# Self-attention and the last phase ordered by tables of times, with a second buffer for the keys' stacks

## The edit

Lists by a table, one batch per period.

Each function that did one operation for several batches is split into one for a single batch. In both phases step, steps and rounds are gone. A table AT gives each operation one number, and every engine's list is its operations sorted by that number plus the batch's index times PERIOD, so that a new batch enters each period. Nothing waits for those times; only the order comes from them. Ks gets a second buffer, which also is filled with zeros and ones in the beginning. Waits are added where batches can now meet in one bank (turn_norm, context_turned, turn_in, kv_product), and phase_last loads and stores batch by batch.

```diff
 def phase_self
-        Ks = sb("Ks", [P, NT, H, P], BF16)
+        Ks = sb2("Ks", [P, NT, H, P], BF16)
...
-        def steps(engine, step):
-            step(None, 0, None, 0, 0, 0)
-            step(0, 0, None, 0, 1, 0)
-            for i in range(0, PAIRS - 1):
-                step(1, i, 0, i, 0, i + 1)
-                step(0, i + 1, 1, i, 1, i + 1)
-            step(1, PAIRS - 1, 0, PAIRS - 1, None, 0)
-            step(None, 0, 1, PAIRS - 1, None, 0)
+        AT = {"qk": 9422, "mt": [13128, 13129], "v": 9430,
+           "s2": [13828, 14089, 14168, 14596, 14647, 14680, 14998, 15033],
+           "st": [10718, 10979, 11449, 11646], "av": [14646, 14997, 15060], "ao": 15343,
+           "s1": [11648, 11831, 12229, 12357, 12562, 12845, 12933, 13036], "back": 15347,
+           "oturn": 15548, "down": 8658, "proj": 16184, "turn": 9176, "mr_act": [12112, 12721],
+           "q1": 8707, "k1": 9001, "ex": [12974, 13133, 13224, 13444, 13723, 14834, 14835, 14836],
+           "so_act": [9597, 11135, 11526, 11863], "oT": 15316, "hq": 8231, "oxT": 15644,
+           "xT": 8411, "qb": 8601, "kb": 8602, "mr_dve": [12412, 12413], "vs": 9315,
+           "qa": [9117, 9332], "kparts": 9761, "h": 6566, "so_dve": [9516, 9762, 10193, 10448],
+           "mx": [10764, 10776, 10777, 10778, 11143, 11494, 11642, 12151], "o": 14336, "x3": 7186,
+           "x4": 14757, "xn": 7632, "mparts": 12300, "qparts": 42967, "rstd": 39268, "xb": 43304}
+        PERIOD = 3700
+
+        def schedule(steps):
+            order = sorted((at + PERIOD * u, at, u) for at in steps for u in range(OWN))
+            for _, at, u in order:
+                steps[at](u)
+
+        def batch(fn, *more):
+            return lambda u: fn(u % 2, u // 2, *more)
...
-            pool.memset(Ks[:, :, :, :], 0.0).then_inc(s_c, 1)
+                pool.memset(Ks[p][:, :, :, :], 0.0).then_inc(s_c, 1)
             pool.memset(zero[:, :], 0.0).then_inc(s_c, 1)
             pool.wait_ge(s_c, PRE)
-            pool.memset(Ks[:, :, :, MR:MR + 3], 1.0).then_inc(s_c, 1)
+            for p in range(2):
+                pool.memset(Ks[p][:, :, :, MR:MR + 3], 1.0).then_inc(s_c, 1)
...
+            schedule({AT["rstd"]: batch(rsqrt), AT["xb"]: batch(residual_bias), AT["qparts"]: batch(q_parts)})
...
+            schedule({AT["down"]: batch(down), AT["turn"]: batch(turn_norm), AT["qk"]: batch(qk), AT["v"]: batch(v),
+                      **{AT["st"][k]: batch(turn_stack, k // 2, k % 2) for k in range(4)},
+                      **{AT["s1"][u]: batch(scores, [u]) for u in range(STEPS)},
+                      AT["mt"][0]: batch(turn_maxima, (0, 1)), AT["mt"][1]: batch(turn_maxima, (2, 3)),
+                      **{AT["s2"][u]: batch(attend, [u]) for u in range(STEPS)},
+                      **{AT["av"][g]: batch(weigh, g) for g in range(STEPS // 2 - 1)},
+                      AT["ao"]: batch(attended), AT["back"]: batch(turn_back), AT["oturn"]: batch(turn_output),
+                      AT["proj"]: batch(project_output)})
...
 def phase_last
-        def rounds(engine, start, round):
-            start(0)
-            for i in range(0, ROUNDS - 1):
-                round(i, True)
-            round(ROUNDS - 1, False)
+        AT = {"ctr": 16471, "cT": 16832, "ckv": 16839, "kvc": 16834, "kmag": 17090, "kln": 17415, "kpow": 17473,
+           "kmax": 17413, "kexp": 18088, "kkeys": 17822, "ksort": 18822, "kchosen": 18823,
+           "kfocus": 18978, "kv": 19460, "stats0": 16569, "rstd": [5263, 11264], "xm": 17155,
+           "turn": [18111, 20115, 21909, 23810], "xT": [17893, 20602, 21292, 23193], "xq": 18112,
+           "qout": 18189, "qmag": 18190, "qln": 18732, "qpow": 18733, "qmax": 18988, "qexp": 19171,
+           "qkeys": 19172, "qsort": 19413, "qchosen": 19638, "qfocus": 19792, "KV": 19414,
+           "yp": 20368, "z": 20752, "rz": 20887, "y": 20888, "xp": 21911, "x5": 21988, "xb": 11758,
+           "stats1": 22280, "xn": 22849, "xM": 23914, "x6": 24551}
+        PERIOD = 1900
...
+        def batch(fn, *more):
+            return lambda u: fn(u % CHAINS, u // CHAINS, *more)
...
+            for u in range(OWN):
+                p, i = u % CHAINS, u // CHAINS
+                if i < ROUNDS - 1:
                     sp.wait_ge(s_ctr[p], i + 1)
-                    load_ctx(p, CHAINS * (i + 1) + p)
-                for p in range(CHAINS):
+                    load_ctx(p, u + CHAINS)
                     sp.wait_ge(s_x5[p], i + 1)
-                    load(p, CHAINS * (i + 1) + p)
-                for p in range(CHAINS):
-                    sp.wait_ge(s_x6[p], i + 1)
-                    store(p, CHAINS * i + p)
...
+                    load(p, u + CHAINS)
+                sp.wait_ge(s_x6[p], i + 1)
+                store(p, u)
```

More of the change, by code:

```diff
@@ L1571, in phase_self @@
         TURNS = 2
-        PRE = 8
+        PRE = 9
         @block.sync
@@ L1695, in output @@
                     act.copy(oT[p][:, 2 * c:2 * c + 2, :], (m0, m1)[c][p][:, :]).then_inc(s_oT[p], 1)
[L1697 to L1723, removed]
+            schedule({AT["hq"]: batch(h_integers), AT["xT"]: batch(turned, 0, m1),
+                      AT["q1"]: batch(lambda p, i: part1(p, i, Qs[p], qf, s_qb, s_p1)),
+                      AT["k1"]: batch(lambda p, i: part1(p, i, Ks[p], kf, s_kb, s_k1)),
+                      **{AT["so_act"][k]: batch(stack_out, k // 2, 2 * (k % 2) + 1, (QS, KS)[k // 2]) for k in range(4)},
+                      AT["mr_act"][0]: batch(maxima_rows, 0), AT["mr_act"][1]: batch(maxima_rows, 2),
+                      **{AT["ex"][u]: batch(exponentials, [u]) for u in range(STEPS)},
+                      AT["oT"]: batch(output), AT["oxT"]: batch(turned, 1, m0)})
         @block.vector
@@ L1854, in result @@
                                   xb[p][:, :, :], ALU.add).then_inc(s_x4[p], 1)
[L1856 to L1894, removed]
@@ L1896, in _ @@
-            steps(dve, step)
+            schedule({AT["h"]: batch(rounded_h), AT["x3"]: batch(residual), AT["xn"]: batch(normed),
+                      AT["qb"]: batch(queries_biased), AT["kb"]: batch(lambda p, i: biased(p, i, kf, m0, s_kp, K.bk, s_kb)),
+                      AT["vs"]: batch(values), AT["qa"][0]: batch(q_again_first), AT["qa"][1]: batch(q_again_second),
+                      AT["kparts"]: batch(k_parts),
+                      **{AT["so_dve"][k]: batch(stack_out, k // 2, 2 * (k % 2), (QS, KS)[k // 2]) for k in range(4)},
+                      **{AT["mx"][u]: batch(maxima, [u]) for u in range(STEPS)},
+                      AT["mparts"]: batch(maxima_parts),
+                      AT["mr_dve"][0]: batch(maxima_rows, 1), AT["mr_dve"][1]: batch(maxima_rows, 3),
+                      AT["o"]: batch(normalised), AT["x4"]: batch(result)})
@@ L1926, in turn_norm @@
                 pe.wait_ge(s_xn[p], 2 * i + 2)
+                if i:
+                    pe.wait_ge(s_x4[p], i)
                 turn(p, m1, xn)
@@ L2043, in project_output @@
                 project(m1, p, K.Wp).then_inc(s_pr[p], 1)
[L2045 to L2086, removed]
@@ L2319, in _, with context_turned_out, context_out, k_logarithm @@
-            rounds(act, start, round)
+            def context_turned_out(p, i):
+                act.wait_ge(s_ctr[p], i + 1)
+                act.copy(cT[p][:, :, :], m0[p][:, 0:ND * V]).then_inc(s_cT[p], 1)
+            def context_out(p, i):
+                act.wait_ge(s_ckv[p], i + 1)
+                act.copy(kvc[p][:, :], m0[p][0:V, :]).then_inc(s_kvc[p], 1)
+            def k_logarithm(p, i):
+                act.wait_ge(s_kf[p], 6 * i + 1)
+                act.activation(kl[p][:, 0, :], kl[p][:, 0, :], ACT.Ln, bias=K.eps[0:V, :]).then_inc(s_kln[p], 1)
@@ new lines, in q_logarithm, with q_power, q_exponential @@
+            def q_logarithm(p, i):
+                act.wait_ge(s_qf[p], 8 * i + 2)
+                act.activation(o[p][:, :, :], o[p][:, :, :], ACT.Ln, bias=K.eps[:, :]).then_inc(s_qln[p], 1)
+            def q_power(p, i):
+                act.wait_ge(s_qln[p], 2 * i + 1)
+                act.activation(o[p][:, :, :], o[p][:, :, :], ACT.Identity,
+                               scale=K.focus[:, :]).then_inc(s_qln[p], 1)
+            def q_exponential(p, i):
+                act.wait_ge(s_qf[p], 8 * i + 3)
+                for t in range(NT):
+                    act.activation(qe[p][:, t, :], o[p][:, t, :], ACT.Exp, bias=qs[p][:, 1, t:t + 1],
+                                   accum_out=qs[p][:, 2, t:t + 1]).then_inc(s_qe[p], 1)
@@ L2321, in _ @@
+            schedule({AT["cT"]: batch(context_turned_out), AT["kvc"]: batch(context_out), AT["kln"]: batch(k_logarithm),
+                      AT["kpow"]: batch(k_power), AT["kexp"]: batch(k_exponential), AT["qout"]: batch(q_out),
+                      AT["qln"]: batch(q_logarithm), AT["qpow"]: batch(q_power), AT["qexp"]: batch(q_exponential),
+                      **{AT["xT"][n]: batch(turned, n) for n in range(TURNS)}})
         @block.vector
```

(124 more changed lines are left out.)

398 lines of the change are left out of this document (106 added, 292 removed).

## What the kernel has to compute

```python
h = _act_fake_quant(jax.nn.silu(gate) * up, clip_down[0])
x = x + jnp.einsum('bsi,hi->bsh', h, _weight_fake_quant(w_down))        # end of the quantised layer
...
attn = jax.nn.softmax(jnp.einsum('bhse,bhte->bhst', q, k) / np.sqrt(HD), axis=-1)   # 16 heads of 16
out = jnp.einsum('bhst,bhte->bhse', attn, v)
x = x + out.transpose(0, 2, 1, 3).reshape(...) @ Wp.T + bp
...
q, k = _focus(q @ Wq.T, f), _focus(k @ Wk.T, f)      # k, v from 77 context rows; softmax of f * log|x|
qh, kh = _topk_sparsify(_to_heads(q)), _topk_sparsify(_to_heads(k))     # keeps 11 of 16 by size
z_inv = jnp.einsum('bnd,bd->bn', qh, kh.mean(axis=1)) + EPS
y = jnp.einsum('bnc,bcd->bnd', qh, jnp.einsum('bnc,bnd->bcd', kh, vh) / n) / z_inv[..., None]
x = x + y.reshape(...) @ Wp.T
...
x = x + jnp.real(jnp.fft.ifft(jnp.einsum('bnd,do->bno', jnp.fft.fft(x), w))) + bias
```

## The kernel as it stood

| | us |
|---|---|
| median of 3 runs (lowest to highest) | 1836.88 (1836.77 to 1840.02) |
| the profiled execution's own time | 1830.78 |
| its span, slowest core | 1829.0 |
| phase_self, from its first down product's inputs to the table of the next phase | 1262 to 1642 |
| first and last of its 8 additions into qf | 1291.0 and 1577.0 |
| phase_last | 1642 to 1829 |

### Profiler output for the unedited kernel

The page is one execution under the profiler, slowest core; times in us unless marked ns, Lnnn a source line. Parts: engine busy times, 40 slices in busy tenths (PEclk is TensorE's granted clock), DMA queues, the critical chain, the costliest instruction groups (busy, mean ns, idle before and its releaser), DMA issues. The chain is left out here.

```text
span 1829.0 us, 31651 instructions; the slowest of 8 cores (1820.8 to 1829.0 us)
## 1 busy us (share of the span) xinstructions
PE 1551.6 (85%) x10022; PEld 1200.7 (66%) x10042; DVE 1243.5 (68%) x3532; ACT 955.3 (52%) x2471; POOL 796.7 (44%) x1670
## 2 busy tenths in 40 slices
PE   5799999999999999999999589994577777756646
PEld 4688888888888888888888344442455555534445
DVE  3467777777777676767764489996566676536795
ACT  2455555555555555556564489994144454424231
POOL 3465656465656565555653367674211111100101
PEclk9899999999999999999999799997699899976777
DMA  5343445332333333332321272222001010000000
GB/s 142 82 143 104 130 95 116 81 101 75 106 82 95 88 89 95 83 102 76 101 55 45 85 215 80 75 67 69 24 7 52 7 52 7 7 24 26 24 23 23
DMA packets 222101, 135.01 MB, mean 74 GB/s; under 512 B 76104, under 2 KB 220656, under 8 KB 221936
## 3 DMA queue, kind: packets, MB, share of 16 engines
q1 hardware_dynamic: 220272, 132.14, 26.5%
q10 hardware_dynamic: 1664, 0.86, 0.2%
HBM read 92.58 MB, written 40.37 MB: 73 GB/s over the span
## 5 line engine op out<-in xcount | busy, mean ns | idle before, releaser
L1007 PE MATMUL a_f<-a_xT,a_Wqgv 128*128 128x256 f32 x768 | 179.3, 383 | 0.0
L1007 PEld LDWEIGHTS a_f<-a_xT,a_Wqgv 128*128 128x128 f32 x768 | 141.4, 191 | 23.1 <-issue 6.3
L449 POOL TENSOR_TENSOR a_rstd<-a_mv,a_lneps 128x4 f32<-128x4 f32 x96 | 19.3, 201 | 313.4 <-DVE a_mv L750 312.4
L742 DVE BATCH_NORM_STATS2 a_stats<-a_x 128x6 f32<-128x256 f32 x384 | 134.1, 412 | 9.0 <-DMA a_x<-in_x 9.0
L488 POOL TENSOR_TENSOR a_Xb<-a_Xb,a_outer 32x14 f32<-32x14 f32 (+6 forms) x448 | 114.3, 255 | 35.1
L484 POOL TENSOR_TENSOR a_outer<-a_Xb,a_Gb 32x14 f32<-32x14 f32 (+6 forms) x448 | 112.2, 250 | 35.3
L1450 PE MATMUL b_g<-b_xT,k_wg 128*128 128x512 bf16 (+1 forms) x372 | 113.5, 384 | 15.4 <-DVE b_h L1410 13.6
L1410 DVE SCALAR_TENSOR_TENSOR b_h<-b_u,b_su,b_si 128x512 f32<-128x512 f32 (+1 forms) x128 | 92.8, 740 | 35.4 <-ACT b_si L1363 30.1
L1397 DVE TENSOR_REDUCE b_parts<-b_h 128x1 f32<-128x1024 f32 x96 | 115.6, 1205 | 0.0
L1450 PE MATMUL b_u<-b_xT,k_wu 128*128 128x512 bf16 (+1 forms) x376 | 113.4, 382 | 0.4
L1325 POOL TENSOR_TENSOR b_h<-b_upp,b_sip 128x512 f32<-128x512 f32 x64 | 81.2, 1270 | 69.9 <-PE b_t L1429 36.9
(11 more groups left out here) (354 smaller groups left out, 4373.3 us busy)
## 6 DMA issues: line engine op xcount, KB each, us to landing
a_x<-in_x SPq DMA_DIRECT2D x64, 256.0 KB, 4.3
a_xT<-in_xT SPq DMA_DIRECT2D x64, 256.0 KB, 5.2
xn_scratch<-a_xno SPq DMA_DIRECT2D x64, 256.0 KB, 2.9
b_x<-xn_scratch SPq DMA_DIRECT2D x32, 512.0 KB, 3.8
a_U_rows<-a_U SPq DMA_DIRECT2D x64, 128.0 KB, 1.8
a_N<-a_N_rows SPq DMA_DIRECT2D x32, 256.0 KB, 3.0
a_M<-a_M_rows SPq DMA_DIRECT2D x32, 256.0 KB, 3.4
h_scratch<-b_h SPq DMA_DIRECT2D x8, 768.0 KB, 6.9
```

What stands on the lines that cost most here:

```text
L742: dve.bn_stats(stats[n][p][:, t, :], x[s][:, t, :]).then_inc(s_st[n], 1)
L1007: last = pe.matmul(bank[:, at:at + T], Wqgv[:, m, k, :], xT[s][:, k, :], start=k == 0, stop=k == ND - 1)
```

## Expected

It took the waiting left by the order of in-order lists, not one full engine, as the bound. Self-attention net -8 us (-12, plus 3.8 for the second Ks) and last phase -21 made -29 on 1836.9: 1808 us, range 1788 to 1830.

## Measured

Run time went down by 4.0%.

The kernel after the change takes 1765.75 us beside 1837.78 us before (medians of four runs each): a ratio of 0.9596, 95% interval 0.9569 to 0.9622. The profiled execution, slowest core against slowest core, went from a span of 1829.0 to 1763.3 us.

A forecast was written before the change was run, and what follows sets the result against it.

The forecast's parts named there:

- TensorE's list is nearly the old step, so the batches come 1 to 2 us closer: Self-attention: sorted by the table, TensorE's period changes little; batches come 1 to 2 us under 40.9, some 12 us over the phase.
- The scores need not wait for the copies of the maxima, 1.8 us a batch: Self-attention: copies of the maxima come sooner, so the scores' wait for them, 1.8 us a batch, goes.
- The turn of xn (the normalised input) keeps its cover and waits about 3 us a batch: Self-attention: the largest wait, about 3 us a batch when steady, keeps the same two score steps as cover.
- The second buffer for the keys' stacks costs 3.8 us at the beginning: Beginning of self-attention: one more memset of 3.5 us ahead of the first rstd, plus 3.8 us with its ones.
- The last phase, -21 us: Last phase: other batches' work fills VectorE's waits, about 17.5 us a period, 35 us for filling and emptying; 166 instead of 187.
- The other side, slower by long chains and an early item that blocks a list: Both phases: pipelines fill as slowly as rounds, last phase gains nothing, self-attention loses; about 1848 us, slower given 0.07.

## Review

### Why the direction was right and the size wrong

The change made the kernel 72 us faster (1837.78 to 1765.75 us, ratio 0.9596). The prediction said 29 us faster, 1808 us with a range of 1788 to 1830, so the time fell out of the range below it. The main cause of the outcome is the order of the engines' lists in both phases. In self-attention it took the spacing of batches from 40.7 to 35.5 us and the phase from 380.2 to 343.8 us; the old lists with five moves made by hand gave 35.7 us. In the last phase the stagger by batch took it from 187.0 to 156.9 us; the new table with the batches in rounds of four again gave 191.8 us. Of the 65.7 us that the profiled spans differ by, 36.4 came from self-attention, which the prediction held to be worth 8, and 30.1 from the last phase, which it held to be worth 21.

- *TensorE's list is nearly the old step, so the batches come 1 to 2 us closer.* This is the step that failed. The first half is true to the eye: the same halves of the same neighbours overlap, and only a few items change places by one or two. The second half does not follow. Five such moves, put by hand into the old step lists with one buffer for the keys' stacks, gave 35.7 us a batch, the same as the whole change (35.5). So these small moves were worth 5 us a batch, not 1 to 2. The prediction read TensorE's list and named two of the five moves, the keys' stacks late and the maxima's copies early. The other three it did not see: the output chain early, the result of the batch before ahead of the fifth maximum, and the queries' last copy ahead of the keys' parts. Each of them changes VectorE's list, two of them TensorE's or ScalarE's too.
- *Pricing each move by the wait that it removes.* That was the prediction's way, and it misleads in both directions. Moving the output chain early, alone, cut TensorE's wait for the normalised output from 6.3 to 1.5 us over four batches and gained nothing (40.5 to 42.1 us a batch), because a wait of 5.2 us for a copy opened at the next place. Moving the keys' stacks late, alone, removed 7.7 us of waits and gained nothing (40.4 to 40.9), with 6.7 us opening. Together each filled the other's gap: 39.3. Adding the earlier maxima gave about 38, the result ahead of the fifth maximum 37.6, and the queries' copy ahead of the keys' parts, with the rounding of h and one of ScalarE's copies moved in the same step, 35.7. My reading, argued from these figures and not tested by itself: the lists of the engines form a ring of waits, and the period gets shorter only when ready work stands at every point where an engine would stop.
- *What the gain consists of, 5.3 us a batch on core 3.* Over four batches the period went from 161.0 to 139.8 us; TensorE's idle time fell from 38.5 to 23.7 us and its busy time from 122.5 to 116.1. So 3.7 us a batch are waits and 1.6 us are the same work at a higher granted clock (0.93 to 0.98). The prediction had no term for the clock. Where the maxima's rows were moved early on top of the first two moves, idle time did not fall (32.5 and 33.8 us over four batches, on two cores) and the whole gain was busy time (124.6 and 118.0 us).
- *The scores need not wait for the copies of the maxima, 1.8 us a batch.* Right that this wait went. But with the first three of the five moves a wait of 1.5 us for the queries' last copy took its place until that copy was moved too, and TensorE waits 0.7 us at the maxima's second turn, after the change as well.
- *The turn of xn (the normalised input) keeps its cover and waits about 3 us a batch.* Right: 2.9 us after the change, the largest wait that is left.
- *The second buffer for the keys' stacks costs 3.8 us at the beginning.* Right. With one buffer in the kernel after the change the first batch came 4.1 us earlier (26.4 instead of 30.5 us), and the spacing was the same (35.45 us). The second buffer is no part of the gain.
- *The last phase, -21 us.* The mechanism was right: other batches' work lies between a product and its reader. With the table kept but the batches in rounds of four again the phase took 191.8 us. The gain was under-estimated, 21 us beside 30.1: filling and emptying was put at 35 us over VectorE's work, and VectorE's idle time over the phase was 28 us, beside 129.0 us of work instead of 131.2. In the middle VectorE was busy 18.88 of 19 us, and the first four results started 16.1 us apart (1669.87 to 1685.96 the first two) where a period of 17.5 us was expected.
- *The other side, slower by long chains and an early item that blocks a list.* It did not happen; phase_last's VectorE waited longest for the first load, 8.7 us.

In this kernel each engine works through its list in order, so an operation that is ready can stand behind others. The Trainium skill's page "PSUM — Partial Sum Buffer", section "Engine vs sequencer instructions", says that the queues of ScalarE, VectorE and GpSimd are strict first-in, first-out. By that rule the trace agrees: with the first four of the five moves VectorE did the keys' parts first, and TensorE waited 1.46 us until a queries' copy of 0.29 us behind them was done; with that copy ahead of them the wait was gone.

### What to carry to other kernels

When several engines run fixed lists around a period, compare the two orders item by item and ask at each wait what ready work would stand there; do not price a move by its own wait, since a single move can gain nothing where five together gain 5.0 of 40.7 us. It also paid here to put a batch's chain early where the engine that it uses stands idle anyway, and to let other batches' work lie between a product and its reader, so that the fullest engine sets the period (16.1 us here, where VectorE's work is 129.0 / 8 = 16.1 us a batch). Before doubling a buffer, look whether the order already keeps its users apart: here the second one only cost 4.1 us of filling.

### What the runs showed of the hardware

Short stops of TensorE were followed, in some batches, by a lower granted clock. Windows of the kernel before (core 4): a stretch with stops of 1.78 and 0.68 us, and the one behind it.

```profile
1375.20:1379.80 4.60, 2.18 (x25) 1.60 (x24) 4.31 (x7) 2.04 (x3) 2.95 (x3) 0.96 0.00 0
1379.80:1383.00 3.20, 3.16 (x24) 2.54 (x24) 3.13 (x6) 2.26 (x3) 0.00 (x0) 0.52 0.02 5
```

Behind a stop of 1.58 us on the same core the twelve matmuls of a down product took 2.67 us at a granted clock of 0.52, near the lower of the two levels (1.2 of 2.4 GHz), and 1.47 us in the kernel after the change at 1.00. Not every such stop was followed by a fall. With the output chain alone early, core 2 had the same two stops, 1.78 and 0.68 us, in two batches one after the other; the stretches behind them:

```profile
1420.50:1423.10 2.60, 2.59 (x21) 2.13 (x22) 2.57 (x5) 1.89 (x2) 0.00 (x0) 0.50 0.00 0
1463.70:1466.30 2.60, 2.20 (x28) 1.68 (x32) 2.57 (x5) 2.37 (x4) 0.00 (x0) 1.00 0.00 0
```

And behind the 2.9 us wait for xn in the kernel after the change the queries' product took 1.89 us in some batches and 3.27 in others. What decides it stays open here.

VectorE's write of xn, two operations on SBUF, took 0.74 us in the beginning of the kernel after the change, when GpSimd had nothing to do beside it. With the output chain early and the keys' stacks late it took 1.67 us: GpSimd's bias addition started 0.23 us behind the start of the first operation, and the second operation took 1.35 us and ended 0.15 us behind that addition. The Trainium skill's page "SBUF — State Buffer", section "SBUF: two separate sides", says that a VectorE operation in a two-port mode, or one with two inputs in SBUF beside a GpSimd operation that reads SBUF, locks a pair of ports shared with GpSimd for the whole instruction, and that whichever of the two engines starts second blocks. By that rule the trace agrees, if the write of xn runs in such a mode, which no row here tells; maxima read from PSUM beside the same addition took 1.22 us, as without it (1.19 to 1.21).
